# A two-layer recurrent kernel: the host lays out the weights, the second layer's weights are made at the first layer's end, the bias is padded, and the turns have new orders

### Which function is being tuned?

```python
# layer 0 attention (q and k scaled), per item
dot = jnp.einsum('bthd,bshd->bhts', q, kk)
out = jnp.einsum('bhts,bshd->bthd', jax.nn.softmax(dot, axis=-1), v).reshape(b, t, k)
return jnp.einsum('btk,ok->bto', out, Wu) + bu
...
# layer 0 experts, two layers
_, topk_idx = jax.lax.top_k(probs, 2)
for e in range(num_experts):
    mask = (topk_idx == e).any(axis=-1)
    expert_out = jnp.einsum('bsh,dh->bsd', x, ew[e]) + eb[e]
    out = out + jnp.where(mask[..., None], expert_out, 0.0)
...
# layer 1 memory
x_n = _rmsnorm_w(x, store_norm_w)
keys = _rmsnorm_w(_split_heads(x_n @ W_K), k_norm_w)
values = _split_heads(x_n @ W_V)
```

### What does the change do?

The host now lays out three arrays: all 39 weight tiles turned as they are used, one array of vectors and ready-made block-diagonal matrices, and the constants. Six transfers bring them in, four of them on ScalarE's queue. The setup block has no TensorE work and waits only for what layer 0 reads. `second_weights` runs on VectorE ahead of the last turn of layer 0, which has one turn more. The expert bias matmul has 128 rows, of which 112 are zero, instead of 16. All `turn` orders of both layers are new.

```diff
-T_Q, T_K, T_V, T_U, T_EXP, T_UP, T_DOWN, T_ROUTE, N_T = 0, 1, 2, 3, 4, 20, 29, 38, 39
+T_Q, T_K, T_V, T_ROUTE, T_U, T_EXP, T_UP, T_DOWN, N_T = 0, 1, 2, 3, 4, 5, 21, 30, 39
...
+        bu_bc = vec[:, V_BU:V_BU + D]
+        rb_bc = vec[:, V_RB:V_RB + 2 * E0].rearrange("p (l e) -> p l e", l=2)
+        exp_b = vec[0:2 * E0, V_EXPB:V_EXPB + 2 * D].rearrange("p (l d) -> p l d", l=2)
+        gate_b = vec[:, V_GATEB:V_GATEB + 3 * H]
+        norm_col = vec[:, V_NORM:V_NORM + 2]
+        knq_bc = vec[:, V_KNQ:V_KNQ + 2 * D]
...
-        w_bd = sb("w_bd", [P, NW])
-        w1_bd = sb("w1_bd", [P, NG * HD])
-        w1t_bd = sb("w1t_bd", [P, 2 * P])
+        w_bd = vec[:, V_BD:V_BD + NW]
+        w1_bd = vec[:, V_BD1:V_BD1 + NG * HD]
+        w1t_bd = vec[:, V_BD1T:V_BD1T + 2 * P]
...
-        exp_bs = sb0("exp_bs", [2 * E0, 2, D], F32R)
+        exp_bs = sb0("exp_bs", [P, 2, D], F32R)
+        maskT0 = sb0("maskT0", [P, 2, 2, S], F32R)
...
-                        sp.dma_start(cst[:, :], consts).then_inc(consts_in, 16)
-                for dst, src in loads:
-                    sp.dma_start(dst, src).then_inc(raw_in, 16)
+                        sp.dma_start(wT[:, 0:T_U, :], weights[:, 0:T_U, :]).then_inc(weights_in, 16)
+                sp.dma_start(wT[:, T_U:T_UP, :], weights[:, T_U:T_UP, :]).then_inc(weights_in, 16)
+                sp.dma_start(wT[:, T_UP:N_T, :], weights[:, T_UP:N_T, :]).then_inc(late_in, 16)
...
-                for dst, src in small:
-                    act.dma_start(dst, src).then_inc(small_in, 16)
-                for n in range(n_groups):
-                    m = min(4, N_T - 4 * n)
-                    act.wait_ge(raw_turned, n + 1)
-                    w = m * P if n < n_groups - 1 else (m - 1) * P + N_R
-                    nc.scalar.activation(wT[:, 4 * n:4 * n + m, :].rearrange("p m n -> p (m n)")[:, 0:w],
-                                         psum[:, n % 4, 0:w], ACT.Copy).then_inc(raw_copied, 1)
+                act.dma_start(cst[:, 0:C_LATE], consts[:, 0:C_LATE]).then_inc(consts_in, 16)
+                act.dma_start(vec[:, 0:V_LATE], vectors[:, 0:V_LATE]).then_inc(vec_in, 16)
+                act.dma_start(vec[:, V_LATE:N_V], vectors[:, V_LATE:N_V]).then_inc(late_in, 16)
+                act.dma_start(cst[:, C_LATE:N_C], consts[:, C_LATE:N_C]).then_inc(late_in, 16)
...
-                pe.wait_ge(raw_in, 16 * len(loads))
-                for n in range(n_groups):
-                    m = min(4, N_T - 4 * n)
-                    if n >= 4:
-                        pe.wait_ge(raw_copied, n - 3)
-                    for t in range(m):
-                        r = N_R if 4 * n + t == T_ROUTE else P
-                        last = nc.tensor.transpose(psum[:, n % 4, t * P:t * P + r], wraw[0:r, 4 * n + t, :], ident[0:r, 0:r])
-                    last.then_inc(raw_turned, 1)
-                pe.wait_ge(small_in, 16 * len(small))
-                pe.wait_ge(rep_src, 1)
-                nc.tensor.matmul(psum[:, 4, 0:HID], cst[0:HD, C_REP8:C_REP8 + P], mem0[:, :], start=True, stop=True)
-                nc.tensor.matmul(psum[:, 4, HID:HID + HD], cst[0:HID, C_REP32:C_REP32 + P], mem1[:, :], start=True, stop=True)
-                nc.tensor.matmul(psum[:, 4, HID + HD:2 * HID + HD], mem1r[:, :, :].rearrange("j h d -> j (h d)"),
-                                 cst[0:HID, C_ID:C_ID + HID], start=True, stop=True).then_inc(mem_rep, 1)
+                pe.wait_ge(weights_in, 2 * 16)
...
-                for q in range(XQ):
+                def rows(q):
                     dve.wait_ge(x_in[q], 16)
-                    for g in range(q * NT // XQ // 4, (q + 1) * NT // XQ // 4):
-                        for t in range(4):
-                            dve.bn_stats(stats[:, bass.ds(g * 4 + t, 1), :].rearrange("p a s -> p (a s)"),
-                                         x_all[:, :, :, :].rearrange("p b t d -> p (b t) d")[:, bass.ds(g * 4 + t, 1), :].rearrange("p a d -> p (a d)")
-                                         ).then_inc(stats_ready, 1)
-                dve.wait_ge(small_in, 16 * len(small))
+                    for g in range(q * NT // XQ, (q + 1) * NT // XQ):
+                        dve.bn_stats(stats[:, g, :], x_all[:, g // TT, g % TT, :]).then_inc(stats_ready, 1)
                 dve.wait_ge(consts_in, 16)
-                dve.tensor_copy(mem1r[:, :, :], mem1[:, :].unsqueeze(1).to_broadcast([HID, H, HD])).then_inc(rep_src, 1)
-                dve.tensor_copy(exp_hi[:, :, :], exp_b[:, :, :]).then_inc(ch.sem, ch.one())
-                dve.tensor_scalar(exp_lo[:, :, :], exp_b[:, :, :], cst[0:2 * E0, C_LOW:C_LOW + 1], None, ALU.mult).then_inc(ch.sem, ch.one())
-                dve.wait_ge(ch.sem, ch.value())
-                dve.scalar_tensor_tensor(out=exp_bs[:, :, :], in0=exp_hi[:, :, :].bitcast(F32), scalar=cst[0:2 * E0, C_LOW + 1:C_LOW + 2],
-                                         in1=exp_lo[:, :, :], op0=ALU.mult, op1=ALU.add).then_inc(ch.sem, ch.one())
-                dve.tensor_copy(sel1[:, :, :], cst[:, C_SEL1:C_SEL1 + 8 * P].rearrange("e (a p) -> e a p", p=P)).then_inc(ch.sem, ch.one())
                 for work, find, n, top_n, fill in ((work0, find0, E0, TOP0, C_FILL0), (work1, find1, E1, TOP1, C_FILL1)):
                     fillers = cst[:, fill:fill + 8 - top_n].unsqueeze(1).to_broadcast([P, TT, 8 - top_n])
                     dve.tensor_copy(work[:, :, n:n + 8 - top_n], fillers).then_inc(ch.sem, ch.one())
                     dve.tensor_copy(find[:, :, top_n:8], fillers).then_inc(ch.sem, ch.one())
                 dve.tensor_copy(ident_r[:, :], ident).then_inc(ch.sem, ch.one())
...
-                for m, (col, c) in enumerate(((0, 0), (1, 1), (0, 2))):
-                    dve.tensor_scalar(w_pro[:, m * D:m * D + D], wraw1[:, c, :], norm_col[:, col:col + 1], None, ALU.mult).then_inc(ch.sem, ch.one())
-                dve.tensor_scalar(w_pro[:, 3 * D:3 * D + 3 * H], graw1[:, :], norm_col[:, 0:1], None, ALU.mult).then_inc(ch.sem, ch.one())
-                dve.wait_ge(mem_rep, 1)
...
-                dve.wait_ge(raw_copied, n_groups)
+                for l in range(2):
+                    dve.tensor_scalar(exp_bs[:, l, :], ident, 0.0, None, ALU.mult).then_inc(ch.sem, ch.one())
+                    for a in range(2):
+                        dve.tensor_scalar(maskT0[:, l, a, :].rearrange("p (t n) -> p t n", t=TT), ident.unsqueeze(1).to_broadcast([P, TT, P]),
+                                          0.0, None, ALU.mult).then_inc(ch.sem, ch.one())
+                rows(0)
+                dve.wait_ge(vec_in, 16)
+                dve.tensor_copy(exp_hi[:, :, :], exp_b).then_inc(ch.sem, ch.one())
+                dve.tensor_scalar(exp_lo[:, :, :], exp_b, cst[0:2 * E0, C_LOW:C_LOW + 1], None, ALU.mult).then_inc(ch.sem, ch.one())
+                dve.wait_ge(ch.sem, ch.value())
+                dve.scalar_tensor_tensor(out=exp_bs[0:2 * E0, :, :], in0=exp_hi[:, :, :].bitcast(F32), scalar=cst[0:2 * E0, C_LOW + 1:C_LOW + 2],
+                                         in1=exp_lo[:, :, :], op0=ALU.mult, op1=ALU.add).then_inc(ch.sem, ch.one())
+                rows(1)
+                dve.wait_ge(weights_in, 16)
                 dve.wait_ge(zeroed, 4)
                 for rep_w, t, signs in ((wq_rep, T_Q, (1, -1, 1)), (wk_rep, T_K, (1, 1, -1))):
                     for r, sign in enumerate(signs):
                         dve.tensor_scalar(
                      rep_w[:, :, :].rearrange("p j (g c) -> p (j g) c", g=NG)[:, :, HD * r:HD * r + HD],
                      wT[:, t, :].rearrange("p (h d) -> p h d", h=H), sign / ATT_SCALE, None, ALU.mult).then_inc(ch.sem, ch.one())
-                dve.tensor_copy(wv_route[:, 0:D], wT[:, T_V, :]).then_inc(ch.sem, ch.one())
-                dve.tensor_copy(wv_route[:, D:D + E0], wT[:, T_ROUTE, 0:E0]).then_inc(ch.sem, ch.one())
-                dve.tensor_copy(w_pro[:, 3 * D + 3 * H:NPRO], wT[:, T_ROUTE, 2 * E0:2 * E0 + E1]).then_inc(ch.sem, ch.one())
+                rows(2)
+                rows(3)
                 dve.wait_ge(stats_ready, NT)
                 layer_stats(dve, ch, False)
 
-        early.close()
+        def second_weights(dve, ch):
+            dve.wait_ge(late_in, 3 * 16)
+            dve.tensor_copy(sel1[:, :, :], cst[:, C_SEL1:C_SEL1 + 8 * P].rearrange("e (a p) -> e a p", p=P)).then_inc(ch.sem, ch.one())
+            dve.tensor_scalar(maskT[:, :], cst[:, C_SEL1:C_SEL1 + S], 0.0, None, ALU.mult).then_inc(ch.sem, ch.one())
+            for m, col in enumerate((0, 1, 0)):
+                dve.tensor_scalar(w_pro[:, m * D:m * D + D], vec[:, V_PRO + m * D:V_PRO + m * D + D], norm_col[:, col:col + 1], None,
+                                  ALU.mult).then_inc(ch.sem, ch.one())
+            dve.tensor_scalar(w_pro[:, 3 * D:3 * D + 3 * H], vec[:, V_PRO + 3 * D:N_V], norm_col[:, 0:1], None, ALU.mult).then_inc(ch.sem, ch.one())
```

(195 more changed lines are left out.)

76 lines of the change are left out of this document (20 added, 56 removed).

### What did one profiled run look like?

The page is one execution under the profiler, slowest core; times in us unless marked ns, Lnnn a source line. Parts: engine busy times, 40 slices in busy tenths (PEclk is TensorE's granted clock), DMA queues, the critical chain, the costliest instruction groups (busy, mean ns, idle before and its releaser), DMA issues. The chain is left out here.

```text
span 941.6 us, 17262 instructions
## 1 busy us (share of the span) xinstructions
PE 801.9 (85%) x5853; PEld 553.5 (59%) x5853; DVE 643.5 (68%) x1767; ACT 556.1 (59%) x908; POOL 269.7 (29%) x249
## 2 busy tenths in 40 slices
PE   0387999999999999999983779999999999999884
PEld 0355666666666666766651346666666666666553
DVE  4245666667676666667623478888888888888876
ACT  0313545555555555555442588888888888888751
POOL 1021344443343434443420122122222222222210
PEclk9767999999999999999987599999999999999987
DMA  8121122212221122211110000000000000000000
GB/s 247 17 91 77 59 90 92 91 49 89 92 91 63 75 92 91 91 69 69 46 46 22 21 1 10 6 21 21 17 19 21 21 21 21 20 21 21 21 12 17
DMA packets 25429, 48.48 MB, mean 51 GB/s; under 512 B 5824, under 2 KB 20608, under 8 KB 21120
## 3 DMA queue, kind: packets, MB, share of 16 engines
q1 hardware_dynamic: 23072, 47.04, 14.0%
q10 hardware_dynamic: 2272, 0.35, 0.2%
HBM read 39.78 MB, written 2.36 MB: 45 GB/s over the span
## 5 line engine op out<-in xcount | busy, mean ns | idle before, releaser
L988 DVE TENSOR_REDUCE mneg<-psum 128x4 fp32r<-128x1024 f32 x128 | 156.6, 1223 | 68.9 <-PE psum L594 67.1
L807 ACT ACTIVATE pT<-psum 128x1024 f32<-128x1024 f32 x128 | 131.0, 1024 | 99.9 <-PE psum L605 98.0
L914 POOL TENSOR_TENSOR xm<-masks,xnT 128x512 f32<-128x512 f32 x64 | 81.2, 1271 | 244.4 <-PE psum L672 192.8
L672 PE MATMUL psum<-xm,wT 128*128 128x256 f32 x512 | 145.4, 414 | 0.0
L672 PEld LDWEIGHTS psum<-xm,wT 128*128 128x128 f32 x512 | 90.9, 197 | 26.6 <-issue 7.9
L914 POOL TENSOR_TENSOR xm<-masks,yT 128x512 f32<-128x512 f32 x64 | 80.7, 1272 | 73.3 <-PE psum L672 68.8
L1369 PE MATMUL psum<-xnTs,wT 128*128 128x256 f32 x288 | 77.7, 399 | 7.6 <-ACT aTq L1722 7.6
L594 PE MATMUL psum<-kst,qst 32*128 32x256 f32 x512 | 66.7, 337 | 14.9 <-DVE mneg L988 11.4
L594 PEld LDWEIGHTS psum<-kst,qst 32*128 32x128 f32 x512 | 40.7, 191 | 58.3 <-issue 54.0
L1510 PE MATMUL psum<-actT,wT 128*128 128x256 f32 x288 | 72.2, 391 | 0.0
L1260 POOL TENSOR_TENSOR slope<-slope,bell 128x512 f32<-128x512 f32 x32 | 42.6, 1353 | 96.8 <-DVE bell L1891 96.8
(11 more groups left out here) (233 smaller groups left out, 1679.5 us busy)
## 6 DMA issues: line engine op xcount, KB each, us to landing
masks<-mask_rows SPq DMA_DIRECT2D x32, 1024.0 KB, 4.6
nwf<-w_bd SPq DMA_DIRECT2D x16, 192.0 KB, 2.1
x_all<-in_L_attn_x SPq DMA_DIRECT2D x4, 512.0 KB, 12.3
hz<-zeros SPq DMA_DIRECT2D x16, 128.0 KB, 2.0
out<-x_all SPq DMA_DIRECT2D x16, 128.0 KB, 1.8
cst<-consts SPq DMA_DIRECT2D x1, 1242.0 KB, 7.1
wraw<-in_L_ffn_routed_up SPq DMA_DIRECT2D x1, 512.0 KB, 5.1
wraw<-in_L_ffn_routed_down SPq DMA_DIRECT2D x1, 512.0 KB, 5.3
```

Of the source, the lines that this page charges most:

```text
L672: last = nc.tensor.matmul(pb[:, 0:S], wT[:, T_EXP + E0 * l + 2 * c + e2, :], xm[:, l, c % 2, e2, :], start=False, stop=(c == NCH - 1 and e ...
L807: nc.scalar.activation(pT[:, (NU * e + u) % NPT, :, :, :].rearrange("p g c n -> p g (c n)"), scr[:, 1, :, :], ACT.Exp).then_inc(probs_read ...
L914: pool.tensor_tensor(xm[:, l, c % 2, :, :], masks[:, l, q, 2 * c:2 * c + 2, :], src.unsqueeze(1).to_broadcast([P, 2, S]), ALU.mult).then_i ...
L988: dve.tensor_reduce(o, scr[:, 0, :, :].rearrange("p g (t n) -> p g t n", t=TT), AX_X, ALU.max, negate=True).then_inc(max_taken.sem, 1)
```

### What were the times without the change?

| | |
|---|---|
| time, median of 3 runs | 945.09 us (945.03 to 946.14) |
| profiled execution, its own time | 943.53 us |
| its span | 941.6 us |
| TensorE busy | 801.9 us (85%) |
| VectorE, ScalarE, GpSimd busy | 643.5, 556.1, 269.7 us |
| TensorE busy at 80 to 300 us (layer 0), granted clock | 209.41 us, 0.97 |
| TensorE busy at 700 to 860 us (layer 1), granted clock | 147.41 us, 1.00 |
| TensorE busy at 500 to 540 us, granted clock | 20.57 us, 0.57 |
| DMA rate at 0 to 10 and 10 to 20 us | 253 and 232 GB/s |
| bias matmuls of layer 0 | 32, 16 rows x 256, median 379 ns |

### Did it help?

New time over old: 0.970, so faster.

The kernel takes 916.87 us (median; 915.36 to 918.81), against 945.62 us before in the same measurement: 28.7 us less. The ratio is 0.970, with a 95% interval of 0.9685 to 0.9715. The profiled execution took 918.81 us, its span 917.0 us (before: 941.6 us).

A forecast was written before the change was run, and what follows sets the result against it. TensorE was taken to set the pace inside both layers, but not in the setup ahead of layer 0. Sum: 945.1 - 17.5 (setup) + 1.3 (moved work) - 3 (orders) = 926 us; likeliest 925.5 us, range 916 to 933 us.

The forecast's parts named there:

- The setup: Ahead of layer 0: without transposes, copies and the wait for all weights, ends near 22 us instead of 39.9, 17.5 us won.
- The work moved to the end of layer 0: VectorE makes the second layer's weights ahead of the last statistics: about 2.0 us, partly hidden by the token update, 1.3 us lost.
- The padded bias: Layer 0's bias matmul grows from 16 to 128 rows, 32 calls of 0.38 us: within 2 us either way.
- The new orders: Both layers: mostly the old cycle cut elsewhere, little to win from waits of 14.5 us and 6.0 us; 3 us in all.
- The forecast's danger: New orders put a 1 us TensorE wait into each of 32 item turns: 32 us against 17.5, about 960 us; slower 0.03.

### Why was the prediction right, and where it was mis-sized?

The main cause is the one forecast, though it is only half of the gain: the setup. Layer 0's first work starts at 24.15 us instead of 41.44 us, 17.3 us earlier, because the weights come in the layout in which they are used. With the new layout alone, old orders and a bias of 16 rows, the kernel took 931.5 us, 14.0 us less than before, of 28.7 us in all. The other half is the padding and the orders.

- The setup was forecast to end near 22 us, when the last of the awaited data would land at 230 to 250 GB/s, and to win 17.5 us. It won 17.3 us. Behind its last weight transfer the old setup had 12.7 us of work, from 27.2 to 39.9 us: 8.7 us of transposes, copies and spreading, of which only the scaled copies of the query and key weights are left (0.9 us, in place before the last statistics), and 4.0 us for the layer norm's roots, which remain but no longer stand behind the weights. The other 4.6 us are from the old last transfer, at 27.2 us, to the new end of the roots, at 22.6 us. That the 22 us came out so well is in part luck. The transfers ran faster, at 371 GB/s over 5 to 20 us, and nearly all had landed by 20 us; what ends the new setup is VectorE, which waits for tokens until 12.6 us and then works on statistics, weights and roots almost without a gap. With TensorE made to wait for the second layer's data too, layer 0 still started at 24.09 us: not waiting for that data is not what won it.
- The work moved to the end of layer 0 was forecast to cost 1.3 us, and did (10.8 us instead of 9.5 us from the last gated output to layer 1's first normalisation).
- The padded bias was forecast within 2 us either way, from 32 matmuls of 0.38 us: this is the step that was mis-sized. Putting 16 rows back cost 6.9 us (923.8 us), and padding the kernel before, with nothing else, won 5.0 us (940.2 us, ratio 0.9912 to 0.9965). I had costed the matmul by its own duration, 0.38 us. Its duration did grow, to 0.47 us in the stretch shown, but what it did to its neighbours was worth more: with 16 rows its weight load began only after 0.33 us of idle time of the load path, and the next load 0.30 us after the start of the matmul. With 128 rows this gap was gone, the load started under running matmuls, and the first expert matmul followed the projection after 1.92 us instead of 2.21 us. The row for it was in the trace of before: 5.0 us of idle time in 15 gaps with no releaser, ahead of those loads. The gain of 0.34 to 0.42 us per item makes 5.4 to 6.7 us over 16 items. The Trainium skill (TensorE: Matmul & The Clock Gate, "Step-by-step: what each phase is for") says that the row count does not matter for the time of a weight load, and that a load is pulled ahead of running matmuls if their row groups do not conflict or if it goes to the background buffer. The load itself agrees (0.18 us with 16 rows, 0.19 us with 128). In these stretches the overlap was there for loads and matmuls of the same 128 rows, while a load of 16 rows behind matmuls of 128 did not start early. Why it did not is not shown; the loads of 32 rows for the attention scores have the same gap.
- The new orders were taken at 3 us in all, from the waits for the maxima; they gave more. Putting layer 0's old orders back gave 920.0 us, 3.1 us more, and the period of an item says 0.30 us x 16 = 4.8 us. With the old orders TensorE waited 11.2 us in 31 waits for the maxima, with the new ones 4.8 us in 5, the bias being padded in both. Putting layer 1's old orders back gave 921.6 us, 4.7 us more, but of this only 0.18 us x 12 = 2.2 us stand in layer 1's steady items, and the last three items take them back. In the profiled executions 3.9 us of the difference arose early in layer 0, where the two kernels have the same orders. What layer 1's orders gave is not shown.
- The forecast's danger, that the new orders put a new wait of 1 us into each of the 32 turns, did not come: the periods fell in both layers, from 26.40 to 25.70 us and from 24.06 to 23.91 us.

The layout added to the kernel before won 14.0 us. Taken out of the kernel after, one at a time, the padding costs 6.9 us, layer 0's orders 3.1 us and layer 1's orders 4.7 us, and all four add up to 28.7 us. Each has an uncertainty of about 3 to 4 us by its interval, so that the exact sum is luck. The trace's steadier numbers, without layer 1, say 17.3 - 1.3 + 0.70 x 16 = 27.2 us.

The forecast of 925.5 us was therefore too high by 8.6 us: it left out the padding's 5 to 7 us, and it took too little for layer 0's orders.

What stays open: the layout alone won 14.0 us where setup and layer 0's end say 16.1 us (17.6 - 1.5). Its trace lost 3.3 us early in layer 0, in a stretch of 22 us with a granted clock of 0.67 instead of 0.77. Whether an earlier start always meets the clock so is not shown: six kernels with the same short setup took 71.8 to 77.5 us from layer 0's start to its first attention copy, three of them with the same orders and rows in layer 0 (73.5, 75.6 and 77.5 us).

### What carries over to other kernels?

Price a setup by what stands behind its last transfer, and look there for work that does not need that transfer at all. Here 8.7 us of transposes, copies and spreading no longer stood there when the host laid the weights out, nor did 4.0 us of roots, and awaiting the second layer's data as well cost nothing at the start. A small matmul between large ones is priced by the gap that it puts into the stream of weight loads, not by its own duration: the two 16-row bias matmuls of an item cost 0.34 to 0.42 us more than the same with 112 rows of zeros. In a software pipeline compare periods over many items, since the first items carry the clock's variation; but read the last items too, since an order that shortens the period can lengthen them, as layer 1's did here.

### What did the runs show of the hardware that was not expected?

- A weight load of 16 rows amid matmuls of 128 rows did not overlap them: 0.33 us idle before the load and 0.30 us from the start of the bias matmul to the next load, against 0 and 0.19 us with 128 rows, though the padded matmul moves and multiplies zeros in 112 rows. A 32-row load of the attention scores behind 128-row matmuls had the same 0.33 us; the kernel after has 39.7 us of idle time in 92 gaps with no releaser ahead of such loads at 60 to 460 us, the longest of 3.1 us.
- The times of one kernel mostly go with the granted clock of the execution: the kernel before with the padding took 933.35 us at 0.956 and 940.69 us at 0.943. It is no exact measure: the kernel before took 943.3 us at 0.947 and 946.0 us at 0.949. The low stretches are early in layer 0, in whose first 60 us TensorE was busy for 42.62 of 59.85 us, and at the change of layers: in the kernel after the granted clock was 0.50, the lower level of 1.2 GHz instead of 2.4 GHz, at 44 to 48 us and at 488 to 500 us. The Trainium skill (TensorE: Matmul & The Clock Gate, "What's actually happening") says that the gate follows how busy TensorE has been. The trace of the kernel after agrees in that the granted clock is 0.99 in layer 0 from 84 to 460 us, where TensorE is busy for 365 of 376 us, and 0.60 at 477 to 488 us, where it does nothing.
- A granted clock of 1.00 at the start of a trace was not borne out by the matmuls. The row reads 1.00 at 0 to 23 us of the kernel after, where TensorE does nothing. With the layout alone it still reads 1.00 at 24 to 39 us, where a query projection's matmuls took 631 ns each, as long as the 634 ns in the kernel before, whose row reads 0.59 over that stretch of layer 0. In the steady part of layer 0 they take 388 ns.
- The new loads (seven transfers and the four of the tokens) moved 371 GB/s at 5 to 20 us, up to 414 GB/s in its last 5 us, where the 35 transfers of before moved 259 GB/s at 5 to 20 us. The page of the profile counts 5824 packets under 512 bytes before and 1712 after. Whether the packets' size, the number of transfers or their queues is the cause was not tried.
